# A fused convolution-attention block: two taps of three output tiles moved to ScalarE, row-wise exponentials in pairs 2 to 5, and new orders

**Profiler page.** How to read it: one execution, slowest core, us unless ns; L and a number is a source line. 1 busy time by engine, 2 the same in 40 slices (tenths; PEclk the granted TensorE clock), 3 DMA queues, 4 the chain that set the end, 5 groups by cost and what they waited for, 6 DMA issues and landing times.

```text
span 320.3 us, 5254 instructions; the slowest of 8 cores (318.0 to 320.3 us)
## 1 busy us (share of the span) xinstructions
PE 307.5 (96%) x1828; PEld 284.8 (89%) x1828; DVE 260.6 (81%) x354; ACT 194.3 (61%) x345; POOL 225.2 (70%) x220
## 2 busy tenths in 40 slices
PE   6897889999999999999999999999999999999996
PEld 6577889879889989898999899988988899999995
DVE  2979899999999999799999999598972399990022
ACT  4378647662864587986444875966144787565510
POOL 4269897797047699995586899864576489978830
DMA  7958440620210010300455010000033302341023
GB/s 174 223 172 276 107 130 18 164 89 2 75 50 2 0 53 1 100 2 0 152 177 124 3 26 25 27 25 2 0 102 114 115 2 75 105 122 43 30 106 125
DMA packets 17466, 25.16 MB, mean 79 GB/s; under 512 B 5694, under 2 KB 14112, under 8 KB 17184
## 3 DMA queue, kind: packets, MB, share of 16 engines
q1 hardware_dynamic: 17296, 24.62, 26.5%
q10 hardware_dynamic: 144, 0.20, 0.2%
HBM read 18.40 MB, written 6.42 MB: 77 GB/s over the span
## 4 chain that ended last, share of the span: by engine, by line
PE 77%; DVE 13%; DMA 4%; ACT 3%; issue 2%; SPq 0%; ACTq 0%
PE mm_ps L494 44%; PE att_ps L458 13%; DVE conv_ps L868 10%; PE mm_ps L445 5%; PE mm_ps L431 5%; PE mm_ps L416 4%; PE att_ps L482 3%; DMA res<-w_v 3%; PE mm_ps L471 1%; DVE y_stage L868 1%; DMA par<-params 1%; ACT a_sb L702 1%; ACT o_pad L635 1%; PE mm_ps L370 0%; ACT L708 0%
## 5 line engine op out<-in xcount | busy, mean ns | idle before, releaser
L868 DVE SCALAR_TENSOR_TENSOR conv_ps<-o_pad,par,conv_ps 128x364 f32<-128x364 f32 (+6 forms) x182 | 127.6, 755 | 20.5 <-ACT conv_ps L653 18.7
L868 DVE SCALAR_TENSOR_TENSOR conv_ps<-x_pad,par,conv_ps 128x728 f32<-128x728 f32 (+1 forms) x84 | 75.8, 947 | 2.0 <-ACT conv_ps L653 1.5
L995 POOL TENSOR_TENSOR o_lo<-y_stage,o_hi 128x784 fp32r<-128x784 f32 (+1 forms) x20 | 28.6, 1435 | 25.6 <-ACT o_hi L662 25.5
L494 PE MATMUL mm_ps<-o_hi,wo_hi 128*128 128x392 f32 x128 | 44.7, 349 | 0.3 <-ACT pt_sb L715 0.3
L458 PE MATMUL att_ps<-a_sb,y_sb 128*98 128x196 f32 x256 | 44.5, 329 | 0.2 <-ACT a_sb L702 0.2
L494 PE MATMUL mm_ps<-o_lo,wo_hi 128*128 128x392 f32 x128 | 43.6, 341 | 0.0
L494 PE MATMUL mm_ps<-o_hi,wo_lo 128*128 128x392 f32 x128 | 43.6, 340 | 0.0
L458 PEld LDWEIGHTS att_ps<-a_sb,y_sb 128*98 128x98 f32 x256 | 41.8, 165 | 1.1 <-issue 0.4
L975 POOL TENSOR_TENSOR bil<-y_sb,par 128x784 f32<-128x784 f32 (+1 forms) x20 | 30.7, 1537 | 10.8 <-ACT y_sb L674 9.6
L494 PE MATMUL mm_ps<-h_hi,wm_hi 128*128 128x392 f32 x96 | 34.1, 355 | 0.0
L494 PE MATMUL mm_ps<-h_hi,wm_lo 128*128 128x392 f32 x96 | 32.8, 341 | 0.0
(11 more groups left out here) (93 smaller groups left out, 641.2 us busy)
## 6 DMA issues: line engine op xcount, KB each, us to landing
res<-x SPq DMA_DIRECT2D x28, 196.0 KB, 2.8
out<-res SPq DMA_DIRECT2D x28, 196.0 KB, 2.1
x_in<-x SPq DMA_DIRECT2D x12, 392.0 KB, 3.4
x_in<-x SPq DMA_DIRECT2D x11, 196.0 KB, 4.8
wk<-w_k SPq DMA_DIRECT2D x1, 1024.0 KB, 8.4
res<-w_v SPq DMA_DIRECT2D x4, 256.0 KB, 7.0
wq<-w_q SPq DMA_DIRECT2D x1, 1024.0 KB, 7.3
res<-w_out SPq DMA_DIRECT2D x4, 256.0 KB, 4.9
```

The lines of the kernel that those rows point to most:

```text
L494: last = nc.tensor.matmul(to[:, 0:PAIR], w[name][:, at:at + P], r(s), start=(s == 0 and m == 0), stop=(s == T - 1 and m == 2))
L868: nc.vector.scalar_tensor_tensor(out=dst[:, part, left:right], in0=covered(pad, images, dy, dx, r0, rows), scalar=taps[:, 9 * t + 3 * dy + ...
L995: nc.gpsimd.tensor_tensor(o_columns(o_lo, m, t), by_row(y_stage[:, slot(2, m, t), 0:G * rows * W], G), o_columns(o_hi, m, t).bitcast(F32), ...
```

**Old kernel.**

- median of 3 runs: 322.33 us (322.32 to 323.66)
- the profiled execution's own time: 322.08 us
- its span on the slowest core: 320.3 us (cores 318.0 to 320.3)
- granted TensorE clock: 0.999 to 1.0 on all cores
- busy: PE, DVE, ACT, POOL: 307.5, 260.6, 194.3, 225.2 us
- busy in 100 to 130 us: PE, DVE, ACT, POOL: 29.32, 29.96, 21.34, 25.98 us
- PE's waits from 85 us to the end: 0.7, 0.3 and 0.3 us
- chain that ended last: PE 77%, DVE 13%, DMA 4%, ACT 3%

**Task.**

```python
out = batchnorm(x, g1, b1, m1, v1)              # x: (128, 512, 14, 14) float32
qkv = dsconv(out, w_qkv_dw, w_qkv_pw)           # 3x3 depthwise, then 512 -> 1536 pointwise
q, k, v = split(qkv); k, v = bilinear_to_7(k), bilinear_to_7(v)
attn = (einsum('bhid,bhjd->bhij', q, k) + bias) * SCALE      # 4 heads, 196 x 49
o = einsum('bhij,bhjd->bhid', softmax(attn), v)
out = dsconv(o, w_out_dw, w_out_pw) + x
residue = out
out = relu(batchnorm(out, g2, b2, m2, v2))
return einsum('bchw,oc->bohw', out, w_mlp) + residue
```

**Patch.**

- For three tiles of the output convolution, (2,0,0), (2,0,1) and (2,0,2), ACT makes the second tap as well, into free room in `z_sb` (`second_tap`); DVE adds seven taps, and POOL adds the ACT part to the staged tile (`merge`) before ACT rounds it to `o_hi`.
- The scale of the scores moves from the exponential into the copy of `a_sb` and, once, into the bias (`scale_bias`).
- In pairs 2 to 5 ACT makes the exponentials in 16 instructions, one to a row, with the negated maximum as bias and the row sum as a second output. POOL's subtraction and DVE's sum are left out for these pairs.
- The orders of loads and stores, PE, ACT, DVE and POOL are new. PE has 79 fillers in place of 80.

```diff
+TWO_BY_ACT = [(0, 0), (0, 1), (0, 2)]
...
+def dve_steps(c, n, t):
+
+    return STEPS - (c == 2 and (n, t) in TWO_BY_ACT)
+
+
+def steps_until(b, tile):
+
+    return sum(dve_steps(*x) for x in STREAM[b][:STREAM[b].index(tile) + 1])
+
...
+BY_ROWS = (2, 3, 4, 5)
+
+
+def others(p):
+
+    return sum(k not in BY_ROWS for k in range(p))
+
...
+            def second_tap(m, t):
+                g, r0, rows = BLOCKS2[m]
+                wait_pv_taken(act, 2 * g + 1, t // 2, 1)
+                for tile in BY_PE:
+                    wait_product(act, "Y", *tile)
+                dy, dx = TAPS[1]
+                nc.scalar.activation(second_at(m, t).rearrange("p (r c) -> p r c", c=W),
+                                     inner(o_pad[:, t * TILE4:], G, dy, dx, r0, rows), ACT.Copy,
+                                     scale=taps2[:, 9 * t + 1:9 * t + 2]).then_inc(second_done, 1)
+
             def high2(m, t):
                 g, r0, rows = BLOCKS2[m]
                 wait_conv(act, 2, m, t)
+                if (m, t) in TWO_BY_ACT:
+                    act.wait_ge(merged, TWO_BY_ACT.index((m, t)) + 1)
 
...
-                                     ACT.Copy).then_inc(bank_free[b], 1)
+                                     ACT.Copy, scale=SCALE).then_inc(bank_free[b], 1)
 
             def exp(p):
-                act.wait_ge(sub_done, p + 1)
-                nc.scalar.activation(s_rows, s_rows, ACT.Exp, scale=SCALE).then_inc(exp_done, 1)
+                if p not in BY_ROWS:
+                    act.wait_ge(sub_done, others(p) + 1)
+                    nc.scalar.activation(s_rows, s_rows, ACT.Exp).then_inc(exp_done, 1)
+                    return
+                act.wait_ge(max_done, p + 1)
+                if p:
+                    act.wait_ge(inv_done, p)
+                for k in range(16):
+                    last = nc.scalar.activation(s_sb[:, k // 2, k % 2, 0:J], s_sb[:, k // 2, k % 2, 0:J], ACT.Exp,
+                                                bias=row_max[:, k:k + 1], accum_out=row_sum[:, k:k + 1])
+                last.then_inc(exp_done, 1)
+
+            def scale_bias():
+                act.wait_ge(bias_ready, 16)
+                nc.scalar.activation(bias[:, :], bias[:, :], ACT.Copy, scale=SCALE).then_inc(bias_scaled, 1)
 
             def take_pt(p, hp):
                 wait_product(act, "PT", p, hp)
@@ -723,6 +776,8 @@
                 else:
...
+                        if (p // 2 - 1, t) in TWO_BY_ACT:
+                            act.wait_ge(second_done, TWO_BY_ACT.index((p // 2 - 1, t)) + 1)
...
+                    act.wait_ge(merged, len(TWO_BY_ACT))
...
-            run(load_x, 0, 1, 3); load_bias(); load_keys(); load_x(0, 3); run(load_x, 1, 0, 2)
-            load_raw(0); load_raw(1); run(load_x, 1, 2, 4); load_raw(2); load_x(2, 0); load_raw(3); load_x(2, 1)
-            load_queries(); load_raw(4); load_raw(5); load_x(2, 2); load_raw(6); load_raw(7); load_raw(8); load_raw(9)
...
+            run(load_x, 0, 1, 4); load_keys(); run(load_x, 1, 0, 3); load_raw(0); load_x(1, 3); load_raw(1)
+            load_bias(); load_x(2, 0); load_raw(2); load_raw(3); load_queries(); run(load_x, 2, 1, 3); load_raw(4)
+            load_raw(5); load_raw(6); load_raw(7); load_raw(8); load_raw(9); load_raw(10); load_x(2, 3); load_x(3, 0)
...
-            back(1, 1, 0); back(1, 2, 0); back(1, 3, 0); spin(2); scores(1, 0); run(turn, 0, 0, 2); scores(1, 1)
-            values(0); spin(5); attend(0, 0); values(1); attend(0, 1); spin(4); run(turn, 1, 0, 2); attend(1, 0)
-            spin(6); attend(1, 1); spin(25); run(keys, 2, 0, 2); back(2, 0, 0); back(2, 0, 1); back(2, 1, 0); spin(2)
-            back(2, 1, 1); back(2, 2, 0); back(2, 2, 1); back(2, 3, 0); back(2, 3, 1); values(2); run(scores, 2, 0, 2)
...
+            back(1, 1, 0); back(1, 2, 0); back(1, 3, 0); run(turn, 0, 0, 2); run(scores, 1, 0, 2); values(0); spin(5)
+            attend(0, 0); values(1); attend(0, 1); spin(4); turn(1, 0); spin(4); attend(1, 0); turn(1, 1); spin(9)
+            attend(1, 1); spin(18); run(keys, 2, 0, 2); back(2, 0, 0); back(2, 0, 1); back(2, 1, 0); back(2, 1, 1)
+            back(2, 2, 0); spin(1); back(2, 2, 1); back(2, 3, 0); back(2, 3, 1); values(2); run(scores, 2, 0, 2)
+            values(3); scores(3, 0); run(out_product, 0); turn(2, 0); scores(3, 1); turn(2, 1); out_product(1, 0)
+            attend(2, 0); out_product(1, 1); attend(2, 1); run(out_product, 1, 2, 4); mlp(0, 0); run(turn, 3, 0, 2)
+            attend(3, 0); mlp(0, 1); attend(3, 1); run(mlp, 0, 2, 4); run(keys, 3, 0, 2); back(3, 0, 0); back(3, 0, 1)
+            back(3, 1, 0); back(3, 1, 1); back(3, 2, 0); mlp(1, 0); back(3, 2, 1); run(mlp, 1, 1, 3); back(3, 3, 0)
+            back(3, 3, 1); mlp(1, 3); run(scores, 4, 0, 2); values(4); run(out_product, 2, 0, 2); scores(5, 0)
+            turn(4, 0); out_product(2, 2); turn(4, 1); scores(5, 1); values(5); out_product(2, 3)
+            run(out_product, 3, 0, 2); attend(4, 0); out_product(3, 2); mlp(2, 0); out_product(3, 3); attend(4, 1)
+            turn(5, 0); mlp(2, 1); attend(5, 0); turn(5, 1); mlp(2, 2); attend(5, 1); mlp(2, 3); run(keys, 4, 0, 2)
             back(4, 0, 0); back(4, 0, 1); back(4, 1, 0); back(4, 1, 1); back(4, 2, 0); back(4, 2, 1); back(4, 3, 0)
...
-            norm(0, 0); first_tap(1, 0, 0); run(norm, 0, 1, 3); first_tap(1, 0, 1); norm(0, 3); norm(1, 0)
-            take_y(0, 0); high_weights(0); norm(1, 1); first_tap(1, 1, 0); take_y(0, 1); first_tap(1, 1, 1)
-            take_y(0, 2); run(norm, 1, 2, 4); high_weights(1); take_y(0, 3); high_weights(2); first_tap(1, 1, 2)
-            take_y(1, 0); high_weights(3); high_yb(0); take_y(1, 1); first_tap(1, 1, 3); norm(2, 0); take_k(0, 0)
...
+            norm(0, 0); first_tap(1, 0, 0); run(norm, 0, 1, 3); first_tap(1, 0, 1); norm(0, 3); run(norm, 1, 0, 2)
+            take_y(0, 0); norm(1, 2); first_tap(1, 1, 0); high_weights(0); take_y(0, 1); first_tap(1, 1, 1)
+            take_y(0, 2); high_weights(1); scale_bias(); take_y(0, 3); norm(1, 3); norm(2, 0); high_weights(2)
+            high_yb(0); first_tap(1, 1, 2); first_tap(1, 1, 3); take_y(1, 0); take_k(0, 0); norm(2, 1); take_y(1, 1)
+            take_a(0, 0, 0); high_weights(3); take_a(0, 1, 0); take_a(0, 2, 0); high_weights(4); take_a(0, 3, 0)
+            first_tap(1, 2, 0); take_y(1, 2); first_tap(1, 2, 1); take_y(1, 3); high_weights(5); high_weights(6)
+            high_weights(7); high_weights(8); take_k(1, 0); exp(0); take_a(1, 0, 0); take_a(1, 1, 0); high_weights(9)
+            take_a(1, 2, 0); take_a(1, 3, 0); norm(2, 2); high_weights(10); first_tap(1, 2, 2); take_pt(0, 0)
+            norm(2, 3); take_pt(0, 1); first_tap(1, 2, 3); take_y(2, 0); high_yb(1); take_v(0); exp(1)
+            high_weights(11); take_pv(0, 0, 0); take_y(2, 1); take_pv(0, 0, 1); take_pv(0, 1, 0); take_v(1)
+            take_pt(1, 0); take_pv(0, 1, 1); take_y(2, 2); take_pv(1, 0, 0); take_pv(1, 0, 1); first_tap(2, 0, 0)
+            take_pt(1, 1); first_tap(2, 0, 1); take_y(2, 3); second_tap(0, 0); run(norm, 3, 0, 2); second_tap(0, 1)
+            take_pv(1, 1, 0); take_k(2, 0); take_pv(1, 1, 1); high_yb(2); first_tap(2, 0, 2); take_k(2, 1)
+            take_a(2, 0, 0); take_a(2, 0, 1); take_a(2, 1, 0); first_tap(2, 0, 3); take_a(2, 1, 1); take_a(2, 2, 0)
+            take_a(2, 2, 1); take_a(2, 3, 0); run(high2, 0, 0, 2); second_tap(0, 2); take_a(2, 3, 1); high_yb(3)
+            take_v(2); first_tap(1, 3, 0); run(high2, 0, 2, 4); take_v(3); first_tap(1, 3, 1); exp(2)
+            run(take_out, 0, 0, 2); relu(0, 0); highh(0, 0); relu(0, 1); norm(3, 2); take_out(0, 2)
+            first_tap(1, 3, 2); highh(0, 1); take_out(0, 3); relu(0, 2); take_pt(2, 0); highh(0, 2); relu(0, 3)
+            take_y(3, 0); norm(3, 3); highh(0, 3); take_pt(2, 1); first_tap(1, 3, 3); take_y(3, 1); take_pv(2, 0, 0)
+            take_pv(2, 0, 1); run(take_out, 1, 0, 2); exp(3); take_out(1, 2); take_pv(2, 1, 0); relu(1, 0)
+            take_out(1, 3); relu(1, 1); take_pv(2, 1, 1); take_mlp(0, 0); take_pt(3, 0); take_y(3, 2); take_pt(3, 1)
...
-                c, n, t = STREAM[b][made[b] // STEPS]
-                step = made[b] % STEPS + 1
+                c, n, t = STREAM[b][tile[b]]
+                first = STEPS + 1 - dve_steps(c, n, t)
...
-                if step == 1:
-
-                    dve.wait_ge(fill[b], made[b] // STEPS + 1)
+                if step == first:
+
+                    dve.wait_ge(fill[b], tile[b] + 1)
...
+                of_tile[b] += 1
+                if step == STEPS:
+                    tile[b], of_tile[b] = tile[b] + 1, 0
...
-                nc.vector.tensor_reduce(row_max[:, :], s_rows, AX_X, ALU.max).then_inc(max_done, 1)
+                nc.vector.tensor_reduce(row_max[:, :], s_rows, AX_X, ALU.max, negate=p in BY_ROWS).then_inc(max_done, 1)
...
-                dve.wait_ge(sum_done, p + 1)
+                if p in BY_ROWS:
+                    dve.wait_ge(exp_done, p + 1)
+                else:
```

(149 more changed lines are left out.)

58 lines of the change are left out of this document (removed).

**After the run.** About level: a run takes 0.24% more time than it did.

The changed kernel took 323.1 us (median of 20 runs, 322.14 to 323.89), the kernel before 322.17 us (median of 20): a ratio of 1.0024, 95% interval 1.0016 to 1.0033. It is slower by 0.8 us by this ratio (0.9 us between the medians), which is clear of the noise but small, where 2.5 us less was forecast.

What follows compares the result with a forecast made beforehand. TensorE was taken to bound the kernel from about 77 us on. Gains of 2.0, 0.34 and 0.66 us sum to -3.0 us, stalls add 0.5 us: 322.3 - 3.0 + 0.5 = 319.8 us, range 317.0 to 324.5.

Steps and rivals of the forecast that it cites:

- What bounds the kernel: From about 77 us on TensorE bounds; what counts is when keys of block 2 start and whether TensorE stays fed.
- Little is left over: Row-wise exponentials, 4 us a pair, hide behind two products of 2.1 us and an attention step; 0.5 us added for stalls.
- The way to the other side: Rows costing 0.4 us or more, 6.4 us a pair: TensorE stands up to 1.5 us at four pairs, 325.3 us; slower 0.22.
- The hole of 2.05 us in front: DVE's wait for the first tap of (1,1,0), ACT standing before a weight part until 16.64 us; closes, about -2.0 us.
- The pause of 0.66 us at 85 us: TensorE's pause before two filler products at 85.23 us should go, -0.66 us, as two shortened tiles each save 0.97 us.
- the 0.34 us of the filler left out behind the keys: The filler behind the keys of block 2 shrinks by one, -0.34 us.
- The relief of VectorE: Remaining DVE relief after 85 us, one tap and four row sums of about 0.96 us: worth nothing by itself.

**Why the prediction was wrong.**

The main cause: **in four pairs the row-wise exponential holds ACT for 5.2 us, in place of 0.88 us, and TensorE, which bounds the kernel from 76 us on, pauses behind each of them**, since ACT in the meantime empties no product bank and the probabilities come later. With these exponentials put back to one instruction a pair (maxima and row sums left out), and everything else of the change kept, TensorE's stretch from the keys of block 2 to the last product fell from 242.5 us to 238.9 us and the kernel took 319.75 us. With the 16 instructions kept and only the row sums left out the stretch was 238.9 us as well (up to 239.65 us on two cores) and the kernel took 319.08 and 319.94 us. So the change as a whole (323.1 us against 322.17 us) is a gain of about 3 us that the reading of the sums takes back, and a little more. Both of these kernels leave out work that the result needs; what the sums would cost on another engine was not run.

- **What bounds the kernel: right.** The forecast said that TensorE's stream, started by the key products of the third block of images (block 2), sets the end, and that only its start and its pauses count. The spans follow this: start 1.2 us earlier, stretch from there to the last product 2.4 us longer, span 320.3 us to 321.5 us.
- **"Little is left over" of the row-wise exponentials, 0.5 us: wrong, the step that failed.** The forecast took 0.25 us a row, 4 us a pair, from one 8-column instruction of 0.21 us, had two products and an attention step cover it, and added 0.5 us for small stalls. Measured are 0.32 us a row, 5.2 us a pair: the row sum is a second instruction of 0.19 us, which no row of the profile before could show. The pauses are 0.35 us once and 0.91 us three times, 3.1 us, and with the slower matmuls right behind them the stretch is 3.6 us longer than without the sums. The cover reasoning held just for the size assumed: at 3.75 us a pair (rows without sums) none of these pauses is left. The Trainium skill, page "ScalarE: Activation LUTs", section "What ACT_TABLE_LOAD costs", gives an ACTIVATE whose bias is a pointer operand as about 280 ns + 0.833 ns an element, 93 ns less where two follow each other: the estimate by it for 49 columns is 321 ns, and one every 228 ns. The profile has 325 to 327 ns for one and 3.75 us for 16 without sums, 0.23 us each, so it agrees. The sum comes on top.
- **The way to the other side: the right mechanism, held for unlikely.** The forecast gave a chance of 0.22 to "slower", by rows of 0.4 us or more, up to 1.5 us of standing at each of four pairs and 325.3 us. This is the mechanism that ruled; at 0.32 us a row it cost up to 0.9 us a pair.
- **The hole of 2.05 us in front: half right.** The forecast had this wait of VectorE for a first tap, with ScalarE held by the load of w_v, close and give 2.0 us. It was read on the slowest core. Before, only cores 0, 4 and 7 had it (2.05, 1.57 and 1.70 us); on the others ACT had its first part of w_v between 14.1 and 14.8 us, on these three only from 16.2 us on. In the changed kernel six cores have no hole and one has 0.36 us, but the slowest, core 5, still has 1.16 us, since ACT waited there for the same load until 17.7 us, which now delays the next tile, (1,1,1). Two later holes of 1.05 and 0.55 us, which the forecast didn't count, shrank to one of 0.3 us on every core. That is 2.2 us less of holes, but core 5 also began its first tap 0.7 us later than core 0 had (8.2 and 7.5 us), and the slowest core's start gained 1.2 us, not 2.0 us.
- **The pause of 0.66 us at 85 us: wrong, it stayed (0.59 us).** The forecast had it go because VectorE saves a tap in each of two tiles that end there. TensorE still waits there for a copy that stands in ScalarE's order behind a first tap, and this one still waits for VectorE. Only the 0.34 us of the filler left out behind the keys was gained: from the keys to the first output product the stretch fell by 0.3 us.
- **The relief of VectorE, counted for that pause and else as worth nothing: not so inside the new orders.** With the second taps of the three tiles back on VectorE the changed kernel took 327.2 us, 4 us more. The first output product came 3.0 us later, and up to 1.4 us more was lost where the clock fell. Against the old orders the gain on that stretch was just the 0.3 us above.
- **A gain that wasn't in the sum:** without the pauses the stretch behind the first output product is 213.0 us, 1.0 us shorter than before; the forecast had no term for it. About 0.5 us of it is one pause of the kernel before, where a product waits for a copy of the turned probabilities, which the new order doesn't have; the rest stays open. In sum: 1.2 us from the start, 1.3 us from the stretch, against 3.6 us for the sums, leave the span about 1.2 us longer, as it was.

**What to carry to other kernels.**

An instruction split into n small ones must be priced with all that each of them emits. Here a row with both a bias by partition and a sum cost 0.32 us, with either one alone 0.23 us, and that 1.4 us in a block of 16 decided between no pause and four pauses of the bounding engine. Where a small in-order engine empties the banks of the one that bounds, ask for the longest time in which it can't empty one, not for its busy share (67% here): what counts is whether the products in flight are longer. And where the time is that of the slowest of several cores, read a hole in front on all of them before it goes into the sum.
